# Second attention scan: the mask of layer 1 added by VectorE from PSUM into SBUF, and the column order of both scans changed

## The chip, the cores and the metric

The kernel runs on one core of a Trainium2 chip. The metric is the device time of one execution in microseconds (us). The engines are TensorE (PE, matmuls; PEld is its weight load), VectorE (DVE), ScalarE (ACT), GpSimd (POOL) and SyncE (SP), which here issues all transfers.

## What is computed

Two Perceiver layers act on 64 latents of width 128 with a context of 6272 rows. Each layer is cross-attention to the context with 16 heads of 8, self-attention, and a mixture of experts. Only layer 1's cross-attention has a mask (64 x 6272, the same for all heads). The part that matters, cut from the reference:

```
score = jnp.einsum('bhqd,bhkd->bhqk', q, k) / jnp.sqrt(jnp.float32(dh))
score = jnp.where(mask == 0, jnp.float32(-1000000000.0), score)      # layer 1 only
attn = jax.nn.softmax(score, axis=-1)
out = jnp.einsum('bhqk,bhkd->bhqd', attn, v)
...
x = x + _L0_xattn_ref(ctx_1024, _layernorm(x), ...)
x = x + _L0_attn_ref(...)
x = x + _L0_ffn_ref(...)
x = x + _L1_xattn_ref(_layernorm(x), ctx_1024, ctx_1024, mask, ...)
x = x + _L1_attn_ref(...)
x = x + _L1_ffn_ref(...)
```

## The kernel before

The program is written by hand for each engine. An engine runs its own instructions in the order of the code, and semaphores (`wait_ge`, `then_inc`) tie the engines together. Nothing reorders the work.

**First scan (`pass_a`, `maxima`).** In each layer the context is projected to keys and values, and 25 rounds of matmuls (L698; in layer 1 also the mask, L692) fill PSUM. VectorE reduces each filled pair of banks to row maxima (L401). `shift_parts` then turns the maxima into a shift for the exponent: five small VectorE instructions from SBUF to SBUF (L412 to L416), two matmuls (L718), and a copy from PSUM (L419) that makes `qshift`. TensorE waits for `qshift` before the second scan.

**Second scan (`pass_b`, `exps`).** The context is 49 tiles of 128 rows, taken two at a time in 25 rounds i. `scores(l, i)` writes the shift (L737, four matmuls), in layer 1 the mask (L744, sixteen matmuls), and then keys times queries (L749, eight matmuls). A round fills four PSUM banks, two slots of 128x1024 numbers. ScalarE exponentiates each slot n from PSUM to `probs` (L310), a ring of four. `pv(l, i, s)` multiplies the probabilities with the values (L765, 16 matmuls for each of the two slots). TensorE's order is: scores of round i+1, then the two `pv` of round i. There are three slot positions in PSUM (`slot_bank`), so `scores` of round i waits until the exponentials up to slot 2i-2 are done:

```python
if i >= 1:
    pe.wait_ge(p_ready, NB * l + 2 * i - 1)
```

**Masks.** SyncE brings the mask in four parts into two buffers that lie in the place of the layer 0 expert weights (`mask_raw`), and GpSimd turns each part into 0 or -2^30 as bf16 (L274, `mask_add`). The weights of layer 0's experts follow after the fourth part (L248). This runs during the first scan of layer 0. On GpSimd's queue there are otherwise only six powers for the layer norms (L264) and one memset (L270).

Of the kernel before, what the change touches and what calls it, by code (L numbers as in the profile page):

```python
# [70 lines left out]
                      ("bq1", 1), ("bk1", 1), ("bv1", D), ("b2", D)))  # L71


def perceiver(nc, x_in, ctx_t, mask, b1_in, mats_in, rows_in, cons_in, f0w12, f1w13, f1w2, out):
    ctx = ExitStack()
    with ctx:
        def sb(name, shape, dt=F32):
            return ctx.enter_context(nc.sbuf_tensor(name, shape, dt))

        def sem(name):  # L80
# [46 lines left out]

        b1 = sb("b1", [128, E0 // 2, H0])
        mask_add = sb("mask_add", [128, 2, S], BF16)
        lat_rows = sb("lat_rows", [128, 2, HG, L], BF16)  # L130
        mask_max = sb("mask_max", [128, 2])
        row_open = sb("row_open", [RG, 2])
# [62 lines left out]
        a_ps, a_used = sem("a_ps"), sem("a_used")  # L195
        mpart_ready, shift_ps, shift_ready = sem("mpart_ready"), sem("shift_ps"), sem("shift_ready")
        s_ps, p_ready, pv_done = sem("s_ps"), sem("p_ready"), sem("pv_done")
        mask_ready, open_known, open_ps, open_ready = (sem(n) for n in
            ("mask_ready", "open_known", "open_ps", "open_ready"))
        osb_ready, oT_ps, ao_ready, aoT_ps, aoT_ready, proj_ps = (sem(n) for n in  # L200
            ("osb_ready", "oT_ps", "ao_ready", "aoT_ps", "aoT_ready", "proj_ps"))
        ao_biased = sem("ao_biased")
# [25 lines left out]
        @block.sync  # L228
        def _(sp):
            sp.dma_start(x[:, :], x_in).then_inc(x_in_sem, 16)  # L230
            sp.dma_start(cons[:, :], cons_in).then_inc(cons_in_sem, 16)
            sp.dma_start(mats[:, 0:3 * D], mats_in[:, 0:3 * D]).then_inc(first_mats_sem, 16)
            for n, (a, b) in enumerate(CTX_PIECES):
                sp.dma_start(ctx_all[:, a:b], ctx_t[:, a:b]).then_inc(ctx_in[n], 16)
            sp.dma_start(mats[:, 3 * D:], mats_in[:, 3 * D:]).then_inc(mats_sem, 16)
            sp.dma_start(rows[:, :], rows_in).then_inc(mats_sem, 16)
            sp.dma_start(b1[:, :, :].rearrange("p a n -> p (a n)"), b1_in).then_inc(b1_sem, 16)


# [7 lines left out]
            sp.wait_ge(mask_ready, 4)  # L247
# [12 lines left out]
        @block.gpsimd  # L260
        def _(pool):
            def power(n):
                pool.wait_ge(var_ready, n + 1)
                nc.gpsimd.tensor_tensor(out=rstd[:, :], in0=var_eps[:, :], in1=neg_half[:, :],  # L264
                                        op=ALU.pow).then_inc(rstd_ready, 1)

            nc.gpsimd.memset(neg_half[:, :], -0.5).then_inc(pool_const, 1)
            pool.wait_ge(pool_const, 1)
            power(0)
            nc.gpsimd.memset(vall[:, :].rearrange("p (n d) -> p n d", d=HD + 1)[:, :, HD:HD + 1], 1.0).then_inc(v_ones_ready, 1)  # L270
            for n in range(4):
                half, part = n // 2, n % 2
                pool.wait_ge(raw_in[n % 2], 16 * NRG * (n // 2 + 1))
                nc.gpsimd.tensor_scalar(mask_add[:, half, part * MH:(part + 1) * MH], mask_raw[:, n % 2, :],  # L274
                                        0.0, MASKED, ALU.is_equal, ALU.mult).then_inc(mask_ready, 1)
            for n in range(1, 6):
                power(n)

# [2 lines left out]
        def _(act):  # L281
# [20 lines left out]

            def exps(l):
                for n in range(NB):
                    act.wait_ge(s_ps, NB * l + n + 1)
                    if n >= PRING:
                        act.wait_ge(pv_done, NB * l + n - PRING + 1)
                    b = slot_bank(n)
                    w = W if n // 2 < NT // 2 else W // 2
                    nc.scalar.activation(probs[:, n % PRING, :].rearrange("p (b n) -> p b n", b=2)[:, :, 0:w], PS[:, b:b + 2, 0:w],  # L310
                                         ACT.Exp, scale=SCALE).then_inc(p_ready, 1)

            def sa_exp(s):
# [32 lines left out]
        def _(dve):  # L346
# [62 lines left out]
            def shift_parts(l):  # L409

                dve.wait_ge(a_used, NA * (l + 1))
                link(nc.vector.tensor_reduce(out=negm[:, :, :], in_=row_max[:, :, :, :], axis=AX.X, op=ALU.max, negate=True))  # L412
                link(nc.vector.tensor_copy(mpart[:, :, :, 0], negm[:, :, :]))
                link(nc.vector.tensor_tensor(out=negm_r1[:, :, :], in0=negm[:, :, :], in1=mpart[:, :, :, 0], op=ALU.subtract))
                link(nc.vector.tensor_copy(mpart[:, :, :, 1], negm_r1[:, :, :]))
                nc.vector.tensor_tensor(out=mpart[:, :, :, 2], in0=negm_r1[:, :, :], in1=mpart[:, :, :, 1],  # L416
                                        op=ALU.subtract).then_inc(mpart_ready, 1)
                dve.wait_ge(shift_ps, l + 1)
                nc.vector.tensor_copy(qshift[:, :], PS[:, 7, 0:HG * L]).then_inc(shift_ready, 1)  # L419

            def open_latents():

# [198 lines left out]
            queries(1)  # L621
            maxima(1)
            shift_parts(1)
            finish(1)
            dve.wait_ge(ao_ready, 3)

# [10 lines left out]
        def _(pe):  # L637
# [92 lines left out]
            def scores(l, i):  # L730
                banks = [slot_bank(2 * i + j // 2) + j % 2 for j in range(NRG)]
                tiles = tiles_of(i)
                n = HG * L
                if i >= 1:
                    pe.wait_ge(p_ready, NB * l + 2 * i - 1)
                for j in range(NRG):
                    nc.tensor.matmul(PS[:, banks[j], 0:n * len(tiles)], ones_b[rg(j), :],  # L737
                                     qshift[rg(j), None, :].to_broadcast([RG, len(tiles), n]),
                                     start=True, stop=False, skip_group_check=True)
                if l:  # L740
                    for k, t in enumerate(tiles):
                        for half in range(2):
                            for j in range(NRG):
                                nc.tensor.matmul(PS[:, banks[j], k * n:(k + 1) * n], mask_add[rg(j), half, t * T:(t + 1) * T],  # L744
                                                 lat_rows[rg(j), half, :, :].rearrange("p a l -> p (a l)"),
                                                 start=False, stop=False, skip_group_check=True)
                for k, t in enumerate(tiles):
                    for j in range(NRG):
                        ins = nc.tensor.matmul(PS[:, banks[j], k * n:(k + 1) * n], kall[rg(j), t * T:(t + 1) * T], qa[rg(j), :],  # L749
                                               start=False, stop=True, skip_group_check=True)  # L750
                        if j % 2 == 1 and t == tiles[-1]:
                            ins.then_inc(s_ps, 1)
# [3 lines left out]
            def pv(l, i, s):  # L756
                n = 2 * i + s
                pe.wait_ge(p_ready, NB * l + n + 1)
                parts = ((0, 3), (3, 4))
                for ha, hb in parts:  # L760
                    for k, t in enumerate(tiles_of(i)):
                        for r in range(2):
                            j, g = 2 * s + r, 2 * k + r
                            m = (HD + 1) * (hb - ha)
                            ins = nc.tensor.matmul(  # L765
                                PS[RG * g:RG * g + m, 6, W // 2 * s + ha * L:W // 2 * s + hb * L],
                                vall[:, t * NV + (HG * j + ha) * (HD + 1):t * NV + (HG * j + hb) * (HD + 1)],
                                probs[:, n % PRING, W * r + HG * L * k + ha * L:W * r + HG * L * k + hb * L],
                                start=False, stop=True, skip_group_check=True)
                ins.then_inc(pv_done, 1)  # L770

# [308 lines left out]
```

## Time and profile before

| | us |
|---|---|
| median of 3 runs | 375.51 (374.16 to 378.21) |
| profiled execution, its own time | 374.43 |
| span in the profile | 372.6 |
| TensorE busy | 309.6 (83%) |
| VectorE busy | 176.5 (47%) |
| ScalarE busy | 136.3 (37%) |
| GpSimd busy | 48.0 (13%) |

In the stages the profile shows, in order: the first scan of layer 0 to about 76.5 us, its second scan to about 139, self-attention and experts to about 180, the first scan of layer 1 to about 252, its second scan to 325, and the rest. The time outside the span is 374.43 - 372.6 = 1.8 us.

How the rows below are read. A timeline row is: start us, length us, engine, line, operation, output<-inputs, shape, count, and in brackets the idle time before it and what ended it. Rows of one line give: count, nanoseconds min/median/max, first and last start. A row of a window gives: start:end, length, then busy us and instruction count of PE, PEld, DVE, ACT and POOL, then TensorE's granted clock (1.00 is 2.4 GHz, 0.50 is 1.2 GHz), the DMA share and GB/s.

### The profile page before, as it was taken

To read this page: it belongs to the slowest core of one execution; us is meant where nothing else is said; L and a number is where in the kernel's file an instruction comes from. 1 tells how busy PE (TensorE), PEld (TensorE's weight loads), DVE (VectorE), ACT (ScalarE), POOL (GpSimd) and SP (SyncE) were. 2 spreads that over 40 slices of the span, in tenths; PEclk is the share of its full clock that TensorE was granted. 3 is DMA by queue.
4 is the path that set the end of the run, shared out by engine and by line. 5 is a ranking of instruction groups with operands and counts; after the bars stand their busy time and mean duration, and the time that the engine had idled before them with its cause. 6 is when DMAs were issued, how large, how long until landed. Compare 5 with 4: busy or idle time off the path is not lost.

```text
span 372.6 us, 9077 instructions
## 1 busy us (share of the span) xinstructions
PE 309.6 (83%) x4193; PEld 172.3 (46%) x4195; DVE 176.5 (47%) x267; ACT 136.3 (37%) x173; POOL 48.0 (13%) x16
## 2 busy tenths in 40 slices
PE   2889888769999996678789989967899999956796
PEld 1343333436666663325334434344566666633234
DVE  3699999997000003543588888781000000044554
ACT  0221222237888870001022222214667667600220
POOL 2009999600000000000000000000000000000000
PEclk9999999969999998559899999999999999975599
DMA  7994762370000000000000000019700000000000
GB/s 265 383 212 92 171 136 41 113 339 4 3 4 2 4 2 2 0 0 2 0 2 0 2 0 3 0 45 394 328 4 3 4 4 4 2 0 2 0 0 5
DMA packets 2551, 23.95 MB, mean 64 GB/s; under 512 B 465, under 2 KB 721, under 8 KB 1234
## 3 DMA queue, kind: packets, MB, share of 16 engines
q1 hardware_dynamic: 2514, 23.37, 19.4%
q8 instruction: 33, 0.54, 0.6%
q14 instruction: 4, 0.03, 0.0%
HBM read 23.34 MB, written 0.03 MB: 63 GB/s over the span
## 4 chain that ended last, share of the span: by engine, by line
PE 54%; DVE 22%; ACT 13%; issue 8%; POOL 1%; DMA 1%; POOLq 0%; DVEq 0%; ACTq 0%
DVE row_max L401 16%; PE PS L698 14%; ACT probs L310 12%; PE PS L749 12%; PE PS L737 5%; PE PS L692 4%; PE PS L744 3%; PE PS L922 2%; PE PS L765 2%; PE PS L666 2%; PE PS L859 1%; PE PS L941 1%; PE PS L880 1%; PE PS L932 1%; DVE xn L362 1%
## 5 line engine op out<-in xcount | busy, mean ns | idle before, releaser
L401 DVE TENSOR_REDUCE row_max<-PS 128x2 f32<-128x1024 f32 x96 | 113.1, 1220 | 20.4 <-PE PS L698 19.3
L310 ACT ACTIVATE probs<-PS 128x1024 f32<-128x1024 f32 (+1 forms) x100 | 95.1, 1004 | 43.1 <-PE PS L749 42.9
L698 PE MATMUL PS<-kall,qa 32*128 32x512 f32 (+1 forms) x416 | 56.0, 612 | 9.0 <-DVE row_max L401 7.2
L765 PE MATMUL PS<-probs,vall 128*9 128x64 f32 (+1 forms) x1568 | 54.2, 278 | 0.0
L749 PE MATMUL PS<-qa,kall 32*128 32x256 f32 x784 | 52.8, 384 | 0.0
L765 PEld LDWEIGHTS PS<-probs,vall 128*9 128x9 f32 (+1 forms) x1568 | 36.1, 99 | 25.6 <-issue 9.3
L274 POOL TENSOR_SCALAR mask_add<-region 128x3136 bf16<-128x3136 int32 x4 | 43.0, 10774 | 22.1 <-DMA region<-mask_in 22.1
L264 POOL TENSOR_TENSOR rstd<-var_eps,neg_half 64x1 f32<-64x1 f32 x6 | 3.3, 546 | 276.5 <-DVE var_eps L358 276.5
L749 PEld LDWEIGHTS PS<-qa,kall 32*128 32x128 f32 x784 | 37.6, 190 | 2.7
L435 DVE COPY o_sb<-PS 128x256 f32<-128x256 f32 x4 | 1.5, 417 | 72.0 <-PE PS L765 72.0
L293 ACT ACTIVATE vall<-PS 128x512 f32<-128x512 f32 (+1 forms) x26 | 14.9, 572 | 51.8 <-PE PS L675 51.8
L675 PEld LDWEIGHTS PS<-mats,region 128*128 128x128 f32 x196 | 23.8, 191 | 18.8 <-issue 18.6
L698 PEld LDWEIGHTS PS<-kall,qa 32*128 32x128 f32 x416 | 19.4, 191 | 24.2 <-DVE row_max L401 13.4
L666 PE MATMUL PS<-region,mats 128*128 128x512 f32 (+1 forms) x52 | 30.2, 665 | 0.1
L675 PE MATMUL PS<-mats,region 128*128 128x128 f32 x196 | 28.8, 289 | 0.0
L737 PE MATMUL PS<-qshift,ones_b 32*128 32x512 bf16 (+1 forms) x200 | 20.1, 385 | 9.2 <-ACT probs L310 2.2
L429 DVE COPY open_t<-PS 128x64 f32<-128x64 f32 x1 | 0.2, 223 | 49.1 <-PE PS L784 49.1
L286 ACT ACTIVATE kall<-PS,cons 128x512 f32<-128x512 f32 (+1 forms) x13 | 8.6, 662 | 38.7 <-PE PS L666 38.7
L692 PE MATMUL PS<-mask_add,lat_rows 32*128 32x512 bf16 (+1 forms) x200 | 15.5, 384 | 8.3 <-DVE row_max L401 7.4
L666 PEld LDWEIGHTS PS<-region,mats 128*128 128x128 f32 x52 | 8.4, 202 | 20.0 <-issue 19.9
L288 ACT ACTIVATE kall<-PS 128x512 f32<-128x512 f32 (+1 forms) x13 | 7.4, 572 | 24.8 <-PE PS L666 24.7
L641 PE MATMUL PS<-cons,xn 64*128 64x64 f32 x6 | 2.0, 334 | 17.1 <-DVE xn L362 17.1
(159 smaller groups left out, 207.9 us busy)
## 6 DMA issues: line engine op xcount, KB each, us to landing
region<-mask_in SPq DMA_DIRECT2D x16, 392.0 KB, 12.2
region<-f1w SPq DMA_DIRECT2D x1, 4608.0 KB, 14.5
region<-f0w SPq DMA_DIRECT2D x1, 4096.0 KB, 13.6
region<-f1w SPq DMA_DIRECT2D x1, 2304.0 KB, 19.7
region<-ctx_t SPq DMA_DIRECT2D x1, 1344.0 KB, 10.3
region<-ctx_t SPq DMA_DIRECT2D x1, 1024.0 KB, 7.5
b<-b_in SPq DMA_DIRECT2D x1, 1024.0 KB, 15.7
mats<-mats_in SPq DMA_DIRECT2D x1, 780.0 KB
```

Source lines behind the costliest of these rows:

```text
L274: nc.gpsimd.tensor_scalar(mask_add[:, half, part * MH:(part + 1) * MH], mask_raw[:, n % 2, :], 0.0, MASKED, ALU.is_equal, ALU.mult).then_i ...
L293: nc.scalar.activation(vall[:, t * NV:(t + n) * NV].rearrange("p (n d) -> p n d", d=HD + 1)[:, :, 0:HD], PS[:, 7, 0:n * D].rearrange("p (n ...
L310: nc.scalar.activation(probs[:, n % PRING, :].rearrange("p (b n) -> p b n", b=2)[:, :, 0:w], PS[:, b:b + 2, 0:w], ACT.Exp, scale=SCALE).th ...
L401: nc.vector.tensor_reduce(out=row_max[:, p, 2 * s:2 * s + 2, c], in_=PS[:, b:b + 2, :], axis=AX.X, op=ALU.max).then_inc(a_used, 1)
L666: nc.tensor.matmul(PS[:, 6, 0:b - a], mat[f"wk{l}"], ctx_all[:, a:b], start=True, stop=True).then_inc(k_ps, 1)
L675: ins = nc.tensor.matmul(PS[:, 7, k * D:(k + 1) * D], ctx_all[:, t * T:(t + 1) * T], mat[f"wv{l}"], start=True, stop=True)
L692: nc.tensor.matmul(PS[:, banks[j], 0:n * len(heads)], lat_rows[rg(j), half, 0:2, :].rearrange("p a l -> p (a l)"), mask_add[rg(j), half, N ...
L698: ins = nc.tensor.matmul(PS[:, banks[j], i * n:(i + 1) * n], qa[rg(j), h * 2 * L:(h + 1) * 2 * L], kall[rg(j), a:b], start=not l, stop=Tru ...
L737: nc.tensor.matmul(PS[:, banks[j], 0:n * len(tiles)], ones_b[rg(j), :], qshift[rg(j), None, :].to_broadcast([RG, len(tiles), n]), start=Tr ...
L744: nc.tensor.matmul(PS[:, banks[j], k * n:(k + 1) * n], mask_add[rg(j), half, t * T:(t + 1) * T], lat_rows[rg(j), half, :, :].rearrange("p ...
L749: ins = nc.tensor.matmul(PS[:, banks[j], k * n:(k + 1) * n], kall[rg(j), t * T:(t + 1) * T], qa[rg(j), :], start=False, stop=True, skip_gr ...
L765: ins = nc.tensor.matmul(PS[RG * g:RG * g + m, 6, W // 2 * s + ha * L:W // 2 * s + hb * L], vall[:, t * NV + (HG * j + ha) * (HD + 1):t * ...
```

## The change

Three things are changed.

1. In layer 1's second scan the sixteen mask matmuls of a round are gone. VectorE adds the mask: it reads a slot from PSUM, adds `mask_t` (bf16, context row on the partition) and writes to SBUF (`open_scores`, two buffers in the place of `b1`). ScalarE's exponential reads from there. TensorE's `scores` of layer 1 waits for the add of the slot, not for its exponential.
2. The mask is brought in once more, transposed (`mask_cols`, 1568 KB), after the third of the four parts is converted, and GpSimd converts it by a fifth instruction. The transfer of layer 0's expert weights waits for that one.
3. In both layers the columns of a slot are ordered head, tile, latent in place of tile, head, latent, so that the mask of two tiles can be repeated over heads. The matmuls of `scores` and `pv` have the same sizes with other strides.

```diff
             sp.wait_ge(mask_ready, 4)
-            sp.dma_start(w12, f0w12).then_inc(w0_sem, 16)
...
+            sp.wait_ge(mask_ready, 3)
+            sp.dma_start(mask_raw[:, 0, :], mask_cols).then_inc(raw_in[0], 16)
+            sp.wait_ge(mask_ready, 5)
+            sp.dma_start(w12, f0w12).then_inc(w0_sem, 16)
...
+            pool.wait_ge(raw_in[0], 16 * (2 * NRG + 1))
+            nc.gpsimd.tensor_scalar(mask_t[:, :], mask_raw[:, 0, :], 0.0, MASKED, ALU.is_equal, ALU.mult).then_inc(mask_ready, 1)
             for n in range(1, 6):
                 power(n)
...
             def exps(l):
                 for n in range(NB):
-                    act.wait_ge(s_ps, NB * l + n + 1)
+                    if l:
+                        act.wait_ge(masked_ready, n + 1)
+                        src = open_scores[:, n % 2, 0:2 * w].rearrange("p (b n) -> p b n", b=2)
+                    else:
+                        act.wait_ge(s_ps, n + 1)
+                        src = PS[:, b:b + 2, 0:w]
...
+            def mask_scores():
+                for n in range(NB):
+                    tiles = min(2, NT - 2 * (n // 2))
+                    b = slot_bank(n)
+                    dve.wait_ge(s_ps, NB + n + 1)
+                    if n >= 2:
+                        dve.wait_ge(p_ready, NB + n - 1)
+                    w = HG * L * tiles
+                    nc.vector.tensor_tensor(
+                        out=open_scores[:, n % 2, 0:2 * w].rearrange("p (r a x) -> p r a x", r=2, a=HG),
+                        in0=PS[:, b:b + 2, 0:w].rearrange("p r (a x) -> p r a x", a=HG),
+                        in1=mask_t[:, None, None, 2 * L * (n // 2):2 * L * (n // 2) + L * tiles].to_broadcast([128, 2, HG, L * tiles]),
+                        op=ALU.add).then_inc(masked_ready, 1)
...
             def scores(l, i):
                 if i >= 1:
-                    pe.wait_ge(p_ready, NB * l + 2 * i - 1)
+                    pe.wait_ge(masked_ready if l else p_ready, 2 * i - 1)
...
-                if l:
-                    for k, t in enumerate(tiles):
-                        for half in range(2):
-                            for j in range(NRG):
-                                nc.tensor.matmul(PS[:, banks[j], k * n:(k + 1) * n], mask_add[rg(j), half, t * T:(t + 1) * T],
-                                                 lat_rows[rg(j), half, :, :].rearrange("p a l -> p (a l)"),
-                                                 start=False, stop=False, skip_group_check=True)
                 for k, t in enumerate(tiles):
                     for j in range(NRG):
-                        ins = nc.tensor.matmul(PS[:, banks[j], k * n:(k + 1) * n], kall[rg(j), t * T:(t + 1) * T], qa[rg(j), :],
+                        ins = nc.tensor.matmul(PS[:, banks[j], 0:n * nt].rearrange("p (a t l) -> p a t l", a=HG, t=nt)[:, :, k, :],
+                                               kall[rg(j), t * T:(t + 1) * T], qa[rg(j), :].rearrange("p (a l) -> p a l", a=HG),
                                                start=False, stop=True, skip_group_check=True)
```

GpSimd's queue from its memset to the end, before: four conversions of the mask.

```order
L270 MEMSET vall 128x784
L274 TENSOR_SCALAR mask_add<-region 128x3136 [waits mask_raw_in_even]
L274 TENSOR_SCALAR mask_add<-region 128x3136 [waits mask_raw_in_odd]
L274 TENSOR_SCALAR mask_add<-region 128x3136 [waits mask_raw_in_even]
L274 TENSOR_SCALAR mask_add<-region 128x3136 [waits mask_raw_in_odd]
L264 TENSOR_TENSOR rstd<-var_eps,neg_half 64x1 [waits var_ready] x5
```

The same place after the change.

```order
L274 MEMSET vall 128x784
L278 TENSOR_SCALAR mask_add<-region 128x3136 [waits mask_raw_in_even]
L278 TENSOR_SCALAR mask_add<-region 128x3136 [waits mask_raw_in_odd]
L278 TENSOR_SCALAR mask_add<-region 128x3136 [waits mask_raw_in_even]
L278 TENSOR_SCALAR mask_add<-region 128x3136 [waits mask_raw_in_odd]
L281 TENSOR_SCALAR mask_t<-region 128x3136 [waits mask_raw_in_even]
L268 TENSOR_TENSOR rstd<-var_eps,neg_half 64x1 [waits var_ready] x5
```

A fifth conversion of the same size stands behind the fourth, and nothing was taken away.

TensorE's queue at the start of layer 1's second scan, before: from the clearing of the sums to the first `pv`.

```order
L723 MATMUL PS<-zeros_b 128x512
L737 MATMUL PS<-qshift,ones_b 128x512 [waits shift_ready]
L737 MATMUL PS<-qshift,ones_b 128x512 x3
L744 MATMUL PS<-lat_rows,mask_add 128x256 x16
L749 MATMUL PS<-qa,kall 128x256 x8
L737 MATMUL PS<-qshift,ones_b 128x512 [waits p_ready]
L737 MATMUL PS<-qshift,ones_b 128x512 x3
L744 MATMUL PS<-lat_rows,mask_add 128x256 x16
L749 MATMUL PS<-qa,kall 128x256 x8
L765 MATMUL PS<-probs,vall 27x192 [waits p_ready]
```

The same place after the change.

```order
L750 MATMUL PS<-zeros_b 128x512
L765 MATMUL PS<-qshift,ones_b 128x512 [waits shift_ready]
L765 MATMUL PS<-qshift,ones_b 128x512 x3
L770 MATMUL PS<-qa,kall 128x4x64 x8
L765 MATMUL PS<-qshift,ones_b 128x512 [waits masked_ready]
L765 MATMUL PS<-qshift,ones_b 128x512 x3
L770 MATMUL PS<-qa,kall 128x4x64 x8
L787 MATMUL PS<-probs,vall 27x192 [waits p_ready]
```

The mask matmuls are gone and the second round waits for VectorE's add; `pv` still waits for the exponential. VectorE's queue at the same place, after the change: the 50 adds (under the name `b`, whose place they write) stand between the shift and the copies of the sums; before, those two were neighbours.

```order
L427 TENSOR_TENSOR mpart<-negm_r,mpart 128x8 [waits dve_step]
L430 CAST qshift<-PS 128x256 [waits shift_ps]
L441 TENSOR_TENSOR b<-PS,mask_t 128x1024 [waits s_ps] x2
L441 TENSOR_TENSOR b<-PS,mask_t 128x1024 [waits p_ready,s_ps] x46
L441 TENSOR_TENSOR b<-PS,mask_t 128x512 [waits p_ready,s_ps] x2
L461 COPY o_sb<-PS 128x256 [waits pv_done]
```

## Rows read from the trace of the kernel before

**Rows 1.** The page's fourth part: the chain that ended last, by engine.

```profile
PE 54%; DVE 22%; ACT 13%; issue 8%; POOL 1%; DMA 1%; POOLq 0%; DVEq 0%; ACTq 0%
```

**Rows 2.** Windows view, second scan of layer 1.

```profile
252.40:323.40 71.00, 65.77 (x1626) 44.56 (x1631) 0.42 (x1) 46.57 (x49) 0.00 (x0) 1.00 0.23 94
```

**Rows 3.** Timeline, one steady round of layer 0's second scan.

```profile
102.14 1.94 ACT L310 ACTIVATE probs<-PS 128x1024 f32<-128x1024 f32 x2 [0.44 <-PE PS L749]
...
103.22 0.40 PE L737 MATMUL PS<-qshift,ones_b 32*128 32x512 bf16 x4
...
104.40 0.90 PEld L765 LDWEIGHTS PS<-probs,vall 128*27 128x27 f32 x32 [0.33 <-ACT probs L310]
...
104.52 1.94 ACT L310 ACTIVATE probs<-PS 128x1024 f32<-128x1024 f32 x2 [0.44 <-PE PS L749]
```

**Rows 4.** Timeline, layer 1's second scan: first round, a steady one, the last.

```profile
253.26 0.39 PE L737 MATMUL PS<-qshift,ones_b 32*128 32x512 bf16 x4 [0.52 <-DVE qshift L419]
...
276.16 1.94 ACT L310 ACTIVATE probs<-PS 128x1024 f32<-128x1024 f32 x2 [0.88 <-PE PS L749]
...
278.98 1.94 ACT L310 ACTIVATE probs<-PS 128x1024 f32<-128x1024 f32 x2 [0.88 <-PE PS L749]
...
322.36 0.29 PE L737 MATMUL PS<-qshift,ones_b 32*128 32x256 bf16 x4
...
323.23 1.94 PE L765 MATMUL PS<-probs,vall 128*27 128x192 f32 x48
```

**Rows 5.** Timeline, two reductions in a row and the matmul that waits for the first.

```profile
244.81 2.36 DVE L401 TENSOR_REDUCE row_max<-PS 128x2 f32<-128x1024 f32 x2 [0.52 <-PE PS L698]
...
246.09 0.61 PE L692 MATMUL PS<-mask_add,lat_rows 32*128 32x512 bf16 x8 [0.90 <-DVE row_max L401]
```

**Rows 6.** Rows of single lines: two VectorE adds from PSUM, two ScalarE sources.

```profile
L487 DVE TENSOR_TENSOR scratch<-PS,sa_negm x4: 411/420/425, 154.5 to 339.5; 128x256 f32<-128x256 f32 x4
...
L510 DVE TENSOR_TENSOR probs<-PS,b x4: 690/690/691, 164.4 to 170.6; 128x512 f32<-128x512 f32 x4
...
L317 ACT ACTIVATE probs<-scratch x4: 416/417/418, 155.0 to 340.0; 128x256 f32<-128x256 f32 x4
...
L342 ACT ACTIVATE probs<-PS x9: 383/383/386, 351.2 to 364.5; 128x256 f32<-128x256 f32 x9
```

**Rows 7.** Timeline, end of layer 0's first scan: shift parts, first matmul after them.

```profile
75.15 0.18 DVE L413 CAST mpart<-negm 128x8 bf16<-128x8 f32 x1
75.37 0.17 DVE L414 TENSOR_TENSOR negm_r<-negm,mpart 128x8 f32<-128x8 f32 x1
...
76.93 0.40 PE L737 MATMUL PS<-qshift,ones_b 32*128 32x512 bf16 x4 [0.52 <-DVE qshift L419]
```

**Rows 8.** Timeline of GpSimd and VectorE, and the row of line 362.

```profile
4.26 1.48 POOL L270 MEMSET vall<- 128x784 f32 x1
...
4.35 1.48 DVE L362 TENSOR_SCALAR xn<-x,mu_var,rstd 64x128 f32<-64x128 f32 x1 [0.45 <-POOL rstd L264]
...
27.85 43.03 POOL L274 TENSOR_SCALAR mask_add<-region 128x3136 bf16<-128x3136 int32 x4 [22.11 <-DMA region<-mask_in]
...
L362 DVE TENSOR_SCALAR xn<-x,mu_var,rstd x6: 337/338/1480, 4.3 to 347.2; 64x128 f32<-64x128 f32 x6
```

**Rows 9.** Windows where the clock fell and rose, and round 2's first matmul.

```profile
77.00:78.00 1.00, 1.00 (x16) 0.84 (x20) 1.00 (x1) 0.00 (x0) 0.00 (x0) 0.62 1.21 524
...
84.00:85.00 1.00, 1.00 (x28) 0.78 (x22) 1.00 (x1) 0.41 (x1) 0.00 (x0) 0.97 0.00 0
...
84.17 0.40 PE L737 MATMUL PS<-qshift,ones_b 32*128 32x512 bf16 x4
```

**Rows 10.** Timeline, the longer of two holes in layer 1's second scan.

```profile
268.97 0.39 PE L737 MATMUL PS<-qshift,ones_b 32*128 32x512 bf16 x2 [0.87 <-issue]
```

**Rows 11.** Page, part 6, transfers: size, microseconds from issue to landing.

```profile
region<-f0w SPq DMA_DIRECT2D x1, 4096.0 KB, 13.6
...
region<-ctx_t SPq DMA_DIRECT2D x1, 1344.0 KB, 10.3
```

More of the change, by code:

```diff
@@ L71, with perceiver @@
                       ("bq1", 1), ("bk1", 1), ("bv1", D), ("b2", D)))
-def perceiver(nc, x_in, ctx_t, mask, b1_in, mats_in, rows_in, cons_in, f0w12, f1w13, f1w2, out):
+def perceiver(nc, x_in, ctx_t, mask, mask_cols, b1_in, mats_in, rows_in, cons_in, f0w12, f1w13, f1w2, out):
     ctx = ExitStack()
@@ L129, in perceiver @@
         mask_add = sb("mask_add", [128, 2, S], BF16)
+        mask_t = sb("mask_t", [128, NT * L], BF16)
+        open_scores = b1[:, :, :].rearrange("p a n -> p (a n)").rearrange("p (b n) -> p b n", b=2)
         lat_rows = sb("lat_rows", [128, 2, HG, L], BF16)
@@ L197, in perceiver @@
         s_ps, p_ready, pv_done = sem("s_ps"), sem("p_ready"), sem("pv_done")
-        mask_ready, open_known, open_ps, open_ready = (sem(n) for n in
-            ("mask_ready", "open_known", "open_ps", "open_ready"))
+        mask_ready, masked_ready, open_known, open_ps, open_ready = (sem(n) for n in
+            ("mask_ready", "masked_ready", "open_known", "open_ps", "open_ready"))
         osb_ready, oT_ps, ao_ready, aoT_ps, aoT_ready, proj_ps = (sem(n) for n in
@@ L304, in exps @@
                 for n in range(NB):
-                    act.wait_ge(s_ps, NB * l + n + 1)
+                    b = slot_bank(n)
+                    w = W if n // 2 < NT // 2 else W // 2
+                    if l:
[4 more added lines that the diff above has]
+                        src = PS[:, b:b + 2, 0:w]
                     if n >= PRING:
                         act.wait_ge(pv_done, NB * l + n - PRING + 1)
-                    b = slot_bank(n)
-                    w = W if n // 2 < NT // 2 else W // 2
-                    nc.scalar.activation(probs[:, n % PRING, :].rearrange("p (b n) -> p b n", b=2)[:, :, 0:w], PS[:, b:b + 2, 0:w],
+                    nc.scalar.activation(probs[:, n % PRING, 0:2 * W].rearrange("p (b n) -> p b n", b=2)[:, :, 0:w], src,
                                          ACT.Exp, scale=SCALE).then_inc(p_ready, 1)
@@ L419, in shift_parts @@
                 nc.vector.tensor_copy(qshift[:, :], PS[:, 7, 0:HG * L]).then_inc(shift_ready, 1)
+            def mask_scores():
+                for n in range(NB):
+                    tiles = min(2, NT - 2 * (n // 2))
+                    b = slot_bank(n)
+                    dve.wait_ge(s_ps, NB + n + 1)
[7 more added lines that the diff above has]
+                        op=ALU.add).then_inc(masked_ready, 1)
             def open_latents():
@@ L623, in _ @@
             shift_parts(1)
+            mask_scores()
             finish(1)
@@ L732, in scores @@
                 tiles = tiles_of(i)
-                n = HG * L
+                n, nt = HG * L, len(tiles)
                 if i >= 1:
-                    pe.wait_ge(p_ready, NB * l + 2 * i - 1)
+                    pe.wait_ge(masked_ready if l else p_ready, 2 * i - 1)
                 for j in range(NRG):
-                    nc.tensor.matmul(PS[:, banks[j], 0:n * len(tiles)], ones_b[rg(j), :],
-                                     qshift[rg(j), None, :].to_broadcast([RG, len(tiles), n]),
+                    nc.tensor.matmul(PS[:, banks[j], 0:n * nt].rearrange("p (a t l) -> p a t l", a=HG, t=nt), ones_b[rg(j), :],
+                                     qshift[rg(j), :].rearrange("p (a l) -> p a l", a=HG)[:, :, None, :].to_broadcast([RG, HG, nt, L]),
                                      start=True, stop=False, skip_group_check=True)
-                if l:
-                    for k, t in enumerate(tiles):
-                        for half in range(2):
-                            for j in range(NRG):
-                                nc.tensor.matmul(PS[:, banks[j], k * n:(k + 1) * n], mask_add[rg(j), half, t * T:(t + 1) * T],
-                                                 lat_rows[rg(j), half, :, :].rearrange("p a l -> p (a l)"),
-                                                 start=False, stop=False, skip_group_check=True)
                 for k, t in enumerate(tiles):
                     for j in range(NRG):
-                        ins = nc.tensor.matmul(PS[:, banks[j], k * n:(k + 1) * n], kall[rg(j), t * T:(t + 1) * T], qa[rg(j), :],
+                        ins = nc.tensor.matmul(PS[:, banks[j], 0:n * nt].rearrange("p (a t l) -> p a t l", a=HG, t=nt)[:, :, k, :],
+                                               kall[rg(j), t * T:(t + 1) * T], qa[rg(j), :].rearrange("p (a l) -> p a l", a=HG),
                                                start=False, stop=True, skip_group_check=True)
@@ L767, in pv @@
                                 vall[:, t * NV + (HG * j + ha) * (HD + 1):t * NV + (HG * j + hb) * (HD + 1)],
-                                probs[:, n % PRING, W * r + HG * L * k + ha * L:W * r + HG * L * k + hb * L],
+                                probs[:, n % PRING, W * r:W * r + HG * L * len(tiles_of(i))]
+                                .rearrange("p (a t l) -> p a t l", a=HG, t=len(tiles_of(i)))[:, ha:hb, k, :],
                                 start=False, stop=True, skip_group_check=True)
@@ L1057 @@
         "mask_in": a["mask_Bx1xSxS2_ik1"][0, 0],
+        "mask_cols": a["mask_Bx1xSxS2_ik1"][0, 0].T.reshape(NT, T, L).transpose(1, 0, 2).reshape(T, NT * L),
         "b1_in": np.broadcast_to(a["L0_ffn_b1"].reshape(E0 // 2, 2, 1, H0), (E0 // 2, 2, L, H0))
```

1 line of the change is left out of this document (removed).

## Prediction

> **What bounds the kernel now.** I read the chain that ended last first: TensorE has 54% of it, VectorE 22%, ScalarE 13% [rows 1]. These are shares over stages with different limits, so the stage of the change is read for itself. The window over layer 1's second scan shows TensorE busy 65.77 of 71 us at full clock, VectorE at 0.42, ScalarE at 46.57 [rows 2]. So TensorE has the work there and VectorE is free. The timeline tells what sets the pace. In layer 0's second scan, which has no mask, a round takes 104.52 - 102.14 = 2.38 us [rows 3]. It is a loop: the first exponential of a round starts at 102.14, the next scores start at 103.22 when it ends (1.08 later), and the next exponential starts 104.52 - 103.22 = 1.30 after that. 1.08 + 1.30 = 2.38. The `pv` matmuls run inside this loop. In layer 1 the round is 278.98 - 276.16 = 2.82 us [rows 4]; the 0.44 more is the mask's matmuls between shift and scores. With 24 rounds between the first scores and the last, removing them without any price would bring 24 x 0.44 = 10.6 us. That is what one hopes for from the change. Two things take it back.
>
> **Part 1: the round of layer 1 after the change.** The new round has VectorE in it, and I add up two loops.
>
> The short loop: scores to the add 1.30 [rows 3], the add, and from its end to the next scores. An add of 128x1024 from PSUM isn't in the trace; two smaller ones are, 420 ns for 256 columns with a repeated second operand and 690 for 512 with a plain one [rows 6]. The step is 270 ns for 256 columns, so 1024 take 690 + 540 = 1230 ns. The reduction of the same size agrees: two in a row last 2.36, and the matmul waiting for the first starts 246.09 - 244.81 = 1.28 after its start [rows 5]. The short loop is 1.30 + 1.28 = 2.58 to 2.60 us. Two adds in a row take 2 x 1.14 = 2.28 (2.36 less one of 1.22), so VectorE itself isn't the bound.
>
> The long loop goes over two rounds. TensorE's order is scores of round i+1, `pv` of slot 2i, `pv` of slot 2i+1, scores of round i+2, and the second `pv` now has to wait for an exponential that comes one add later. Before, the second exponential began 0.92 after the first and was over in time. Now: scores to first add 1.30; second add starts 1.14 later; it takes 1.23 and 0.06 to release ScalarE (the 1.28 of [rows 5] again); exponential to `pv` 1.08, and 0.03 more because it reads SBUF (417 against 383 ns, [rows 6]); 16 `pv` matmuls 0.45, half of the 0.90 for 32 [rows 3]. Sum 1.30 + 1.14 + 1.23 + 0.06 + 1.11 + 0.45 = 5.29 for two rounds, 2.65 for one. The long loop wins, and I take 2.65. Bounds: 2.58 (short loop alone) and 2.72 (adds 1.28 apart, not 1.14).
>
> The saving is 24 x (2.82 - 2.65) = 4.1 us; by the bounds 2.4 to 5.8. The end of the scan gets a stage longer. Before, the last scores start at 322.36 and the last `pv` ends at 323.23 + 1.94 = 325.17, 2.8 later [rows 4]. After, the last slots (half size) pass through an add and then an exponential: add starts at 0.93, two half adds 0.61 + 0.73, exponential 0.6, `pv` 0.3 and the drain 0.2, together 3.4. Price 0.6. The scan before also has two holes in which TensorE waited for nothing the profile shows, one of 0.87 [rows 10]; all in all the 24 rounds take 322.36 - 253.26 = 69.1 against 24 x 2.82 = 67.7, so the holes cost 1.4 [rows 4]. They lie under the transfer of layer 1's expert weights. The new round has fewer instructions and about 0.4 us of waiting in it, so I let half of the 1.4 be hidden: -0.7, bounds 0 and -1.4. Part 1: -4.1 + 0.6 - 0.7 = **-4.2**, from -1.8 to -6.6.
>
> **Part 2: the fifth conversion on GpSimd.** GpSimd's four conversions run without a gap from 27.85 for 43.03 us, to 70.88, 10.76 each [rows 8]. The fifth starts there if its data is in. Its transfer is issued at the end of the third, 60.1, with 1568 KB. At the rate of the 4096 KB transfer it lands 5.2 us later, at the rate of the 1344 KB one (which had others ahead) 12.0 [rows 11]: 65.3 or 72.1. So the fifth conversion runs from 70.88 to 81.64, or at the latest from 72.1 to 82.9. Before, GpSimd was idle from 70.88 on. Under that time lie `shift_parts` of layer 0: the cast L413 at 75.15 and the subtraction L414 at 75.37, both from SBUF to SBUF, and TensorE's second scan starts at 76.93 behind them [rows 7].
>
> Does GpSimd hold them up? One place in the trace answers. The layer norm's L362, from SBUF to SBUF, takes 338 ns in five of its six executions. The first starts at 4.35 while GpSimd's memset (4.26 to 5.74) runs, takes 1.48 and ends at 5.83, 0.09 after the memset [rows 8]. It was held for as long as GpSimd's instruction ran. The reductions of the first scan ran beside the conversions and were not held, but they read PSUM. L413 and L414 are of the kind of L362. If they are held, L413 ends at 81.64 + 0.09 = 81.73 in place of 75.33, and all that follows moves by **+6.4**; nothing covers it, since TensorE has run out of work. Bounds: 0 (not held), 7.6 (late landing).
>
> The Trainium skill ("SBUF — State Buffer", "Who interferes with whom" and "SBUF: two separate sides") speaks against the change here: the port pair that VectorE and GpSimd share is an exclusive lock, held for a whole instruction, and wanted by a VectorE instruction in a two-port mode or, against a GpSimd instruction that reads SBUF, by one with two SBUF inputs. L362's 1.48 us agrees. By that page the cast and the subtraction are both held, the sum is the one above; without the rule and the row it would be the second rival's.
>
> In layer 1 GpSimd is idle at this place, so nothing is held there.
>
> **Part 3: TensorE's clock and the weights' transfer.** Before, the granted clock fell to 1.2 GHz at about 77.4 (0.62 over 77 to 78) after TensorE had been without work, and was back at 84.03 (0.97 over 84 to 85) [rows 9]. The first two rounds of layer 0's scan took 84.17 - 76.93 = 7.24 [rows 7, 9] against 4.76 at full clock. That price is already paid. After the change TensorE has no work for 6.4 us more, starts at the low clock and needs again about two rounds of work. I take 0; a round at the low clock costs 7.24 / 2 - 2.38 = 1.2 more, so the bounds are -1.2 and +1.2. The expert weights of layer 0 (4096 KB) start at 81.6 and not 70.9, landing 13.6 later at 95 [rows 11]; they are needed after 160, so that costs nothing itself. But they now lie under TensorE's second scan as layer 1's weights do (6912 KB, 1.4 us of holes). By size: 1.4 x 4096 / 6912 = **+0.8**, bounds 0 and 1.4.
>
> **Part 4: column order.** Same matmuls, same columns, runs of 64 numbers in place of 256. No row shows such a stride; the shapes and counts stay, so 0. TensorE's scores are in the loop of both scans, so a cost would show in layer 0's 2.38: 0.05 us on it would be 2.4 over both. Extra waits on VectorE's queue touch nobody: behind the adds stand the copies of the sums, which wait for the last `pv` anyway.
>
> **The sum.** -4.2 + 6.4 + 0 + 0.8 + 0 = +3.0. Against the profiled execution: 374.43 + 3.0 = 377.4. That execution lies 1.1 below the median of the runs, so the forecast is 375.5 + 3.0 = 378.5.
>
> **The rivals.**
> *A. GpSimd doesn't hold VectorE.* For it: the row that speaks for holding is a memset and a larger instruction; L413 and L414 have 8 columns, and no conversion ran beside such a one. Against it: 1.48 in place of 0.34 is plain. Then +0.8 - 4.2 = -3.4: 372.1, from 370 to 374.5.
> *B. The add is slower than 1.23 and the scan of layer 1 loses too.* The add counts once as distance and once as length in the long loop: at 1.23 + x the loop is 5.29 + 2x, and it reaches the old 2.82 at x = 0.18, an add of 1.41. Above that the scan gets slower than before. For it: the add's second operand is bf16 with two repeated dimensions and it waits on two semaphores. Against: the repeated operand of L487 costs nothing [rows 6]. At 1.5: 24 x 0.10 + 0.6 + 6.4 + 0.8 = +10, 385.7; from 383 on.
> *C. The wanted case:* layer 1 falls to layer 0's 2.38 and nothing is held: -9.5, 366. It would need the second `pv` not to wait for a later exponential, and the sums above leave 3% for it.
>
> **How the numbers follow.** My forecast (held, layer 1 gains 2 to 6) has 0.76, and goes from 375.0 to 382.0; A has 0.15, B 0.06, C 0.03. The range must leave out at most 2 in 10: 371.5 to 382.5 leaves out B, C and the ends of the others. A run of this kernel tells a change from none at about 1%, 3.8 us. My forecast lies at +3.0 with a spread of some 2, so 0.30 of its 0.76 is slower by more than 1%, 0.45 within, 0.01 faster; A gives 0.08 faster and 0.07 same; B is slower, C faster. Sum: faster 0.12, same 0.52, slower 0.36.
>
> **What would show it.** Held: L413 or L414 of layer 0 lasts over 6 us and ends with GpSimd's fifth conversion at about 81.7, TensorE's scan begins near 83.3, and the same lines in layer 1 last 0.18. Layer 1's round: 2.65, adds of 1.23, TensorE waiting before the second `pv` for the exponential and not before the scores; if it waits before the scores at 2.58, the short loop rules. Layer 0's round stays 2.38; if not, the column order costs. I am wrong if the fifth conversion and the shift don't meet, or if the add isn't near 1.23.

## The result and the profile after

| | before | after |
|---|---|---|
| median of the runs | 374.30 (31 runs) | 377.81 (31 runs) |
| ratio, 95% interval | | 1.0086 (1.0067 to 1.0105) |
| profiled execution / its span | 374.43 / 372.6 | 377.85 / 376.1 |
| VectorE busy | 176.5 | 240.8 |
| GpSimd busy | 48.0 | 58.8 |

The change makes the kernel slower by 0.9%, 3.2 us by the ratio. The forecast was +3.0. The ratios here leave out executions more than 1.5% above the fastest of the same kernel: three of the 31 after, and in experiment 1 the profiled one. The small number is the sum of a large loss and a large gain, and both can be read.

The loss is at the end of layer 0's first scan. The timeline of the kernel after shows there GpSimd's last two conversions and VectorE's shift parts. Line 278 is the fourth conversion and 281 the fifth, line 424 is the cast that was L413, line 425 the subtraction that was L414, and 765 TensorE's first shift matmul of the second scan:

```profile
60.57 10.77 POOL L278 TENSOR_SCALAR mask_add<-region 128x3136 bf16<-128x3136 int32 x1
...
71.32 10.77 POOL L281 TENSOR_SCALAR mask_t<-region 128x3136 bf16<-128x3136 int32 x1
...
75.59 6.55 DVE L424 CAST mpart<-negm 128x8 bf16<-128x8 f32 x1
82.12 0.35 SPq L252 DMA_DIRECT2D region<-f0w  x1
82.17 0.17 DVE L425 TENSOR_TENSOR negm_r<-negm,mpart 128x8 f32<-128x8 f32 x1
...
83.82 0.61 PE L765 MATMUL PS<-qshift,ones_b 32*128 32x512 bf16 x4 [0.52 <-DVE qshift L430]
```

A cast of eight numbers per partition lasts 6.55 us. It ends at 75.59 + 6.55 = 82.14, and GpSimd's instruction at 71.32 + 10.77 = 82.09. In layer 1, where GpSimd is idle, the same line takes 0.18. The row of the line shows both:

```profile
L424 DVE CAST mpart<-negm x2: 185/3366/6546, 75.6 to 258.3; 128x8 bf16<-128x8 f32 x2
```

TensorE starts layer 0's second scan at 83.82 in place of 76.93 [rows 7], 6.89 later: 6.37 is the cast (6.55 in place of 0.18), 0.44 had come before (the cast starts at 75.59, not 75.15), and 0.08 lies between the cast and the scan, where two matmuls took 0.37 in place of 0.27.

The gain is in layer 1's second scan. The window over it (columns as in the windows before) shows TensorE with less work and VectorE with 59.61 us of it [rows 2]:

```profile
258.00:329.00 71.00, 59.86 (x1278) 38.16 (x1279) 59.61 (x57) 51.91 (x50) 0.00 (x0) 1.00 0.25 102
```

The timeline of its first matmul, of two of its rounds, and of its last scores:

```profile
260.09 0.40 PE L765 MATMUL PS<-qshift,ones_b 32*128 32x512 bf16 x4 [0.52 <-DVE qshift L430]
...
262.68 0.40 PE L765 MATMUL PS<-qshift,ones_b 32*128 32x512 bf16 x4 [1.32 <-DVE b L441]
...
263.98 2.35 DVE L441 TENSOR_TENSOR b<-PS,mask_t 128x1024 f32<-128x1024 f32 x2 [0.23 <-PE PS L770]
...
265.24 2.19 ACT L321 ACTIVATE probs<-b 128x1024 f32<-128x1024 f32 x2 [0.40 <-DVE b L441]
265.46 0.10 PEld L765 LDWEIGHTS PS<-qshift,ones_b 32*128 32x128 bf16 x4
265.46 0.39 PE L765 MATMUL PS<-qshift,ones_b 32*128 32x512 bf16 x4
...
267.48 0.64 PE L787 MATMUL PS<-probs,vall 128*27 128x192 f32 x16 [0.19 <-ACT probs L321]
...
268.05 0.40 PE L765 MATMUL PS<-qshift,ones_b 32*128 32x512 bf16 x4
...
324.56 0.29 PE L765 MATMUL PS<-qshift,ones_b 32*128 32x256 bf16 x4
```

From shift matmul to shift matmul it is 2.78 and 2.59 in turn, 5.37 for two rounds, and so through the scan: the last starts at 324.56, (324.56 - 260.09) / 24 = 2.69 for one, against 2.82 before [rows 4]. The loop can be walked through these rows: scores at 262.68, first add 263.98, second add 1.13 later (265.11), its exponential at 265.24 + 1.13 = 266.37, the second `pv` at 267.48, where TensorE had waited 0.19 for ScalarE, and the scores after the next at 268.05. Before the scores at 265.46 and at 268.05 there is no wait, as there is before the second ones of the scan (1.32 at 262.68); the wait is before the `pv`.

The span's difference of 3.5 us, put together from the two traces: start of layer 0's second scan +6.89; its 24 rounds 59.68 against 59.61, +0.07; from there to the start of layer 1's second scan -0.13; its 24 rounds 64.47 against 69.10, -4.63; from the last scores to the end 51.54 against 50.24, +1.30.

### The profile page after: what moved, and what is told of

It reads as the page before. It is cut to its first block, busy times and chain, and to the rows that moved or that the text cites. A ratio compares the mean times of both kernels' runs of the same rounds, so it can differ in the third digit from the quotient of the medians.

```text
span 376.1 us, 8393 instructions
## 1 busy us (share of the span) xinstructions
PE 301.5 (80%) x3801; PEld 164.7 (44%) x3803; DVE 240.8 (64%) x317; ACT 140.7 (37%) x173; POOL 58.8 (16%) x17
## 4 chain that ended last, share of the span: by engine, by line
PE 48%; DVE 30%; ACT 11%; issue 9%; DMA 1%; POOL 1%; SPq 0%; POOLq 0%; DVEq 0%; ACTq 0%
DVE row_max L412 16%; PE PS L725 13%; ACT probs L321 10%; PE PS L770 9%; DVE b L441 7%; PE PS L719 4%; PE PS L765 4%; PE PS L787 3%; PE PS L945 2%; DVE mpart L424 2%; PE PS L693 2%; PE PS L882 1%; DMA region<-ctx_t 1%; PE PS L964 1%; PE PS L903 1%
## 5 line engine op out<-in xcount | busy, mean ns | idle before, releaser
L787 PE MATMUL PS<-probs,vall 128*9 128x64 f32 (+1 forms) x1568 | 59.2, 278 | 7.7 <-ACT probs L321 7.7
L441 DVE TENSOR_TENSOR b<-PS,mask_t 128x1024 f32<-128x1024 f32 (+1 forms) x50 | 57.9, 1198 | 9.4 <-PE PS L770 8.9
L321 ACT ACTIVATE probs<-b 128x1024 f32<-128x1024 f32 (+1 forms) x50 | 51.9, 1040 | 18.7 <-DVE b L441 16.9
L321 ACT ACTIVATE probs<-PS 128x1024 f32<-128x1024 f32 (+1 forms) x50 | 47.5, 1004 | 23.3 <-PE PS L770 23.3
L770 PEld LDWEIGHTS PS<-qa,kall 32*128 32x128 f32 x784 | 39.6, 190 | 3.1
```

The costliest lines, as they stand in the source:

```text
L321: nc.scalar.activation(probs[:, n % PRING, 0:2 * W].rearrange("p (b n) -> p b n", b=2)[:, :, 0:w], src, ACT.Exp, scale=SCALE).then_inc(p_r ...
L441: nc.vector.tensor_tensor(out=open_scores[:, n % 2, 0:2 * w].rearrange("p (r a x) -> p r a x", r=2, a=HG), in0=PS[:, b:b + 2, 0:w].rearran ...
L770: ins = nc.tensor.matmul(PS[:, banks[j], 0:n * nt].rearrange("p (a t l) -> p a t l", a=HG, t=nt)[:, :, k, :], kall[rg(j), t * T:(t + 1) * ...
L787: ins = nc.tensor.matmul(PS[RG * g:RG * g + m, 6, W // 2 * s + ha * L:W // 2 * s + hb * L], vall[:, t * NV + (HG * j + ha) * (HD + 1):t * ...
```

## The experiments

**1. The fifth conversion started later.** One wait is added on GpSimd:

```diff
             pool.wait_ge(raw_in[0], 16 * (2 * NRG + 1))
+            pool.wait_ge(shift_ready, 1)
             nc.gpsimd.tensor_scalar(mask_t[:, :], mask_raw[:, 0, :], ...
```

> The changed kernel, with one wait more: GpSimd starts the fifth conversion only when layer 0's shift is copied (shift_ready), so it no longer meets shift_parts. Theory (VectorE is held by GpSimd's instruction): the cast of line 424 lasts 0.18 in both layers, layer 0's second scan starts 6.4 us sooner, and the time falls by 6.4 against the changed kernel, to 371.4, which is 2.9 (0.8%) below the kernel before. Rival (the cast waited for something else, such as the extra transfer at that time): the cast stays long or the stall moves, and the time stays near 377.8.

Measured: 370.85 median, before on the same chip 373.73, ratio 0.9906 (0.9875 to 0.9937). The timeline (line numbers are one higher than in the kernel after):

```profile
75.30 0.18 DVE L425 CAST mpart<-negm 128x8 bf16<-128x8 f32 x1
...
77.08 0.39 PE L766 MATMUL PS<-qshift,ones_b 32*128 32x512 bf16 x4 [0.30 <-DVE qshift L431]
...
77.17 10.78 POOL L282 TENSOR_SCALAR mask_t<-region 128x3136 bf16<-128x3136 int32 x1 [5.24 <-DVE qshift L431]
```

The cast is back at 0.18 and TensorE starts at 77.08. The conversion runs beside a VectorE reduction from SBUF (the mask's maximum, 76.94 to 90.15), which still takes 13.21. From 1.0086 to 0.9906 are 6.7 us, where 6.4 were expected: the loss is where it was said to be, and one wait turns the change into a gain.

**2. The fifth conversion alone.** The kernel before, with the transfer of `mask_cols` and the fifth conversion as in the change, and nothing else; its result isn't used.

```diff
-            sp.wait_ge(mask_ready, 4)
+            sp.wait_ge(mask_ready, 3)
+            sp.dma_start(mask_raw[:, 0, :], mask_cols).then_inc(raw_in[0], 16)
+            sp.wait_ge(mask_ready, 5)
             sp.dma_start(w12, f0w12).then_inc(w0_sem, 16)
...
+            pool.wait_ge(raw_in[0], 16 * (2 * NRG + 1))
+            nc.gpsimd.tensor_scalar(mask_t[:, :], mask_raw[:, 0, :], 0.0, MASKED, ALU.is_equal, ALU.mult).then_inc(mask_ready, 1)
```

> The kernel before, with only the second mask transfer and GpSimd's fifth conversion added; nobody uses its result. Theory: the first cast of layer 0's shift lasts 6.5 us and ends with the conversion, and the time is 374.3 + 6.4 = 380.8 (ratio 1.017). Rival (the stall comes from the other parts of the change): 374.3.

Measured: 382.61 median against 373.73, ratio 1.0213 (1.0162 to 1.0265). The stall is there without the rest of the change. The loss is 8.0 us by the ratio; the 1.017 expected lies near the lower end of the interval. The timeline, a window in layer 1's second scan, and the starts of three of its rounds:

```profile
71.18 10.77 POOL L280 TENSOR_SCALAR mask_t<-region 128x3136 bf16<-128x3136 int32 x1
...
74.08 7.92 DVE L418 CAST mpart<-negm 128x8 bf16<-128x8 f32 x1
...
83.69 0.61 PE L742 MATMUL PS<-qshift,ones_b 32*128 32x512 bf16 x4
```

```profile
262.00:266.00 4.00, 2.88 (x36) 1.69 (x32) 0.00 (x0) 1.41 (x2) 0.00 (x0) 0.50 1.02 442
```

```profile
270.27 0.40 PE L742 MATMUL PS<-qshift,ones_b 32*128 32x512 bf16 x4
...
273.09 0.39 PE L742 MATMUL PS<-qshift,ones_b 32*128 32x512 bf16 x4
...
275.91 0.40 PE L742 MATMUL PS<-qshift,ones_b 32*128 32x512 bf16 x4
```

In this execution the first scan was 1.1 us sooner (cast at 74.08 and not 75.15), and the cast lasted the longer for it: 7.92, ending at 82.00, with the conversion's end at 81.95. What counts is when GpSimd is done. TensorE started at 83.69, 6.8 later than before. The span is 9.9 longer than before, and the other 3.1 us go mostly with the clock. In layer 1's second scan the granted clock is at its lower level at the start (0.50), which it isn't in the kernel before, and the first two rounds take 4.30 and 4.60 in place of 2.82, 3.3 more together. Layer 0's rounds take 0.8 more. Against that, the holes of 1.4 are gone: the rounds from 270.27 on take 2.82. The other four executions are 1.6 to 2.4 us shorter than this one, at a mean granted clock of 0.910 to 0.919 and not 0.897, so this one is not typical; how their 8 us of loss divide isn't shown.

**3. The column order alone.** The kernel before, with the slots' columns in the new order in `scores` and `pv`, and the mask matmuls kept:

```diff
-                        ins = nc.tensor.matmul(PS[:, banks[j], k * n:(k + 1) * n], kall[rg(j), t * T:(t + 1) * T], qa[rg(j), :],
+                        ins = nc.tensor.matmul(PS[:, banks[j], 0:n * nt].rearrange("p (a t l) -> p a t l", a=HG, t=nt)[:, :, k, :],
+                                               kall[rg(j), t * T:(t + 1) * T], qa[rg(j), :].rearrange("p (a l) -> p a l", a=HG),
```

> The kernel before, with only the columns of a slot ordered head, tile, latent in both layers; the mask stays in matmuls with the new stride. Theory (runs of 64 numbers cost TensorE nothing): rounds of 2.38 in layer 0 and 2.82 in layer 1, ratio 1.000. Rival: a cost of 0.05 us or more in a round, 2.4 us or more in all (ratio above 1.006).

Measured: 374.07 against 373.73, ratio 1.0003 (0.9972 to 1.0035). In its trace the steady rounds are 2.38 in layer 0 and 2.82 in layer 1. The order costs nothing that can be measured.

**4. The second `pv` behind the next scores.** On top of experiment 1, for layer 1 only:

```diff
                     if i + 1 < NPAIR:
                         scores(l, i + 1)
-                    for s in range(2):
-                        pv(l, i, s)
+                    if l and i >= 1:
+                        pv(l, i - 1, 1)
+                    pv(l, i, 0)
+                    if not l or i + 1 == NPAIR:
+                        pv(l, i, 1)
```

> The first experiment's kernel, and in layer 1's second scan the pv of a round's second slot is issued after the next scores and not before them. Theory (the pace of layer 1 is the loop over two rounds through the second add, its exponential and the second pv): that loop is cut, the loop scores, add, scores remains, and the round falls from 2.69 to 2.58 with every round alike; 24 x 0.11 = 2.6 us, 368.8 in all. Rival (VectorE's add or ScalarE bounds the round): it stays 2.69 and the time 371.4.

Measured: 368.16 against 373.73, ratio 0.9841 (0.9803 to 0.9880). The median is 2.7 us below that of experiment 1 on the same chip. A round in the timeline:

```profile
264.50 0.40 PE L766 MATMUL PS<-qshift,ones_b 32*128 32x512 bf16 x4 [0.32 <-DVE b L442]
...
265.81 2.36 DVE L442 TENSOR_TENSOR b<-PS,mask_t 128x1024 f32<-128x1024 f32 x2 [0.23 <-PE PS L771]
...
267.09 0.39 PE L766 MATMUL PS<-qshift,ones_b 32*128 32x512 bf16 x4 [0.32 <-DVE b L442]
```

Every round is 2.58 to 2.59, and now TensorE waits before the scores, for the add: 1.31 from the scores to the add and 1.28 from there to the next scores. The short loop rules. So the pace of the kernel after was the loop over two rounds, not VectorE's rate: the adds and exponentials are the same here.

**5. The first cast made by a reduction.** The shift's first cast becomes a maximum over one element:

```diff
-                link(nc.vector.tensor_copy(mpart[:, :, :, 0], negm[:, :, :]))
+                link(nc.vector.tensor_reduce(out=mpart[:, :, :, 0], in_=negm[:, :, :, None], axis=AX.X, op=ALU.max))
```

> The changed kernel, with the first cast of the shift (line 424) made by a reduction over a dimension of one element, which writes the same numbers. Theory (GpSimd's conversion holds VectorE instructions of certain kinds, a cast from SBUF to SBUF and one with two SBUF inputs): the reduction takes about 0.2 us, and the subtraction behind it (line 425, two SBUF inputs) is held to the conversion's end in its place, over 6 us; TensorE's second scan starts at the same time as in the changed kernel. Rival 1 (only one-input casts are held): the subtraction takes 0.17 and the second cast (line 426) is held. Rival 2 (any access of VectorE to SBUF is held while GpSimd reads it): the reduction is held as the cast was. The time stays at 377.8 in all three; the rows tell.

Measured: one time, 377.24 (before on this chip 374.2). The timeline:

```profile
70.20 10.77 POOL L281 TENSOR_SCALAR mask_t<-region 128x3136 bf16<-128x3136 int32 x1
```

```profile
74.84 0.19 DVE L424 TENSOR_REDUCE mpart<-negm 128x8 bf16<-128x8 f32 x1
75.06 3.15 DVE L425 TENSOR_TENSOR negm_r<-negm,mpart 128x8 f32<-128x8 f32 x1
78.25 2.77 DVE L426 CAST mpart<-negm_r 128x8 bf16<-128x8 f32 x1
```

The reduction isn't held; rival 2 falls. The subtraction is held, so rival 1 falls too. But it is let go at 78.21, before the conversion ends (80.97), and not at the end, as the theory had it. The cast behind it is held for the rest, to 81.02. No expectation had that.

**6. Three buffers for the masked scores.** On top of experiment 4, the third buffer in `scratch`, and the add waits for the exponential three slots back:

```diff
+        def opened(n):
+            return scratch[:, 0:2 * W] if n % 3 == 2 else open_scores[:, n % 3, :]
...
-                    if n >= 2:
-                        dve.wait_ge(p_ready, NB + n - 1)
+                    if n >= 3:
+                        dve.wait_ge(p_ready, NB + n - 2)
```

> The fourth experiment's kernel with three SBUF buffers for the masked scores in place of two (the third in the place of the self-attention's scratch). Theory (two buffers cost only at the scan's end, where the last add waited for the last but two exponentials): rounds stay 2.58, the last pv ends 0.3 to 0.4 us sooner after the last scores (4.3 to 3.9), time 367.8. Rival (the adds' buffers take part in the pace): rounds below 2.58, and more than 1 us gained.

Measured: 368.10 against 374.20, ratio 0.9826 (0.9767 to 0.9886). Rounds stay 2.58. From the last scores to the end of the last `pv` (318.11 + 1.67) it is 3.89 against 4.30 in experiment 4.

```profile
315.89 0.29 PE L769 MATMUL PS<-qshift,ones_b 32*128 32x256 bf16 x4 [0.32 <-DVE b L445]
...
318.11 1.67 PE L791 MATMUL PS<-probs,vall 128*27 128x192 f32 x32 [0.48 <-ACT probs L325]
```
The expected 0.4 us can be seen in the trace and not in the time: the two kernels' intervals overlap.

**7. Both casts made by reductions.** As in 5, and the second cast (line 426) likewise.

> The changed kernel with both casts of the shift (lines 424 and 426) made by reductions over one element. In the fifth experiment the reduction was not held, the subtraction with two SBUF inputs was held 3.15 us and let go 2.8 us before the conversion's end, and the cast behind it was held to the very end. Theory (an instruction with two SBUF inputs is let go before the end of GpSimd's conversion, only a cast waits for all of it): the subtraction ends some 2.8 us before the conversion, the second subtraction is not held again, TensorE's second scan starts 2.8 us sooner and the time is 377.8 - 2.8 = 375.0. Rival (the point at which it was let go was chance, and the second subtraction or a reduction is held in turn): the shift ends with the conversion and the time stays at 377.8.

Measured: 375.48 (before on this chip 374.57), ratio 1.0023 (0.9991 to 1.0055), against 1.0086 of the kernel after: 2.4 us less, with 2.8 expected. The timeline:

```profile
72.72 10.77 POOL L281 TENSOR_SCALAR mask_t<-region 128x3136 bf16<-128x3136 int32 x1
...
77.30 3.43 DVE L425 TENSOR_TENSOR negm_r<-negm,mpart 128x8 f32<-128x8 f32 x1
80.77 0.19 DVE L426 TENSOR_REDUCE mpart<-negm_r 128x8 bf16<-128x8 f32 x1
80.99 0.20 DVE L427 TENSOR_TENSOR mpart<-negm_r,mpart 128x8 bf16<-128x8 f32 x1
```

The subtraction is let go at 80.73, 8.01 after the conversion's start. In experiment 5 it was 78.21 - 70.20 = 8.01 as well. So in both the subtraction with two SBUF inputs is held to the same point, 8.0 of the conversion's 10.77 us; a cast was held to the end in all three executions in which one met the conversion, and the second subtraction, after that point, runs in 0.20 beside GpSimd. What happens at 8.0 us isn't shown.

## Why the prediction was right

Term by term, the forecast against the two traces: the held cast +6.4 and +6.37; the rounds of layer 1 -4.1 and -3.2; its holes -0.7 and -1.4; the end of the scan +0.6 and +1.3; the transfer under layer 0's scan +0.8 and +0.07; in no term, +0.4 (0.44 + 0.08 - 0.13). The sums are +3.0 and +3.5. The mechanism of the two large terms was right. That the sum came out so close is in part luck: the rounds and the end cost 1.6 us more than forecast, the two terms on holes 1.4 us less. The absolute number, 378.5 against 377.81, started from a median of three runs (375.5), which lay 1.2 above that of 31.

**The held cast (+6.4).** Measured 6.37 in the profile, and 6.7 by taking it away in experiment 1. The step rested on one row of the trace before, L362's 1.48 us beside a memset [rows 8], and on where GpSimd's fifth conversion would lie. Both held: the transfer of `mask_cols`, issued at 60.62, landed in 6.6 us, within 5.2 to 12.0, and the conversion began at 71.32 without a gap behind the fourth. That L414 would be held in the same way as L413 was not right, as experiments 5 and 7 show. Experiment 2 shows that this part alone makes the loss. By the Trainium skill ("SBUF — State Buffer", "Who interferes with whom") the loser is blocked fully for the whole instruction. The cast agrees with it (end of the conversion plus 0.05). The subtraction doesn't: 8.0 of 10.77 us. The measurement decides; in the kernel after it changes nothing, since the cast comes first.

**The round of layer 1 (2.65).** Measured 2.69. The mechanism was right: experiment 4 cuts the long loop and the round falls to the 2.58 of the short one. Of the terms, 1.30, 1.14, 1.23, 0.06 and 1.11 were measured as 1.30, 1.13, 1.22, 0.04 and 1.11. The mis-sized one is the last, 0.45 for sixteen `pv` matmuls, taken as half of 32 without a wait: from the second `pv` to the scores it is 268.05 - 267.48 = 0.57. That is 0.06 a round, 1.4 us; with the small ones the other way the rounds came out 0.9 us over the forecast.

**The holes and the weights' transfer (+0.8 and -0.7).** Wrong both, and both in the same direction, by 0.7 us each. Layer 0's rounds stay 2.38 under the transfer of its expert weights; the price was 0. The step that failed is the price of a transfer taken by its size. Layer 1's second scan has no hole any more, -1.4. Both lie within the bounds; why the holes vanished in layer 1 and didn't come in layer 0 wasn't tested. Experiment 3, which keeps the mask's matmuls, has them still (rounds of 3.37 and 4.16 in place of 2.82 near 261 and 267). But experiment 2 keeps these matmuls too, and its three rounds from 270.27 take 2.82 each while the weights' transfer runs (issued at 258.72, landing 20.2 us later). In the kernel before the holes began 11.6 and 17.4 us after that issue, and these three rounds span 11.5 to 20.0 us after it. The transfer and the mask's matmuls together don't always make a hole, and the cause stays open.

**The end of the scan (+0.6).** Measured +1.30: 4.11 from the last scores to the last `pv` against 2.81. The estimate let the last add start at once. It waited for an exponential, since there are two buffers; 0.4 of the 0.7 missing is that, as far as experiment 6 tells, which has experiment 4's order.

```profile
326.63 0.69 DVE L441 TENSOR_TENSOR b<-PS,mask_t 128x512 f32<-128x512 f32 x1 [0.44 <-ACT probs L321]
327.36 0.63 ACT L321 ACTIVATE probs<-b 128x512 f32<-128x512 f32 x1 [0.30 <-DVE b L441]
328.04 0.63 PE L787 MATMUL PS<-probs,vall 128*27 128x192 f32 x8 [0.31 <-ACT probs L321]
```

**The clock (0).** In the profile of the kernel after the first two rounds of layer 0 take 91.14 - 83.82 = 7.32 against 7.24. Right there, but experiments 2 and 4 show how loose this is: the third round of experiment 2 still took 2.90, and in experiment 4 the second took 2.38, since the clock was back a round sooner, at full level from 79 to 80 us:

```profile
79.00:80.00 1.00, 0.40 (x8) 0.39 (x12) 1.00 (x1) 1.00 (x2) 1.00 (x1) 1.00 0.00 0
```

The 77.4 at which the prediction lets the clock fall is a misreading: 0.62 over 77 to 78 puts it at 77.24. Nothing hangs on it.

**The column order (0).** Confirmed by experiment 3.

**The rivals.** A (not held) is refuted by the cast's row and by experiment 1. It is the rival that the prediction means where it says "the second rival's". B would have needed an add of 1.41; it took 1.22. C is refuted, but experiments 1 and 4 get part of it: with both repairs the change brings -1.6%, and the rounds then go at the short loop's 2.58, not at 2.38.

## What to carry to other kernels

Before putting work on an engine that "is idle", look at what runs on its neighbour at that time: a long GpSimd instruction can hold a tiny VectorE one until it ends, and here a single such row in the old trace, with the times at which the two would meet, was enough to price it. When a stage is put into a pipeline, write out every loop through the in-order queues, also those over two rounds; here the pace came from a wait in front of the second `pv`, and moving that one behind the next scores gave 2.7 us. If a change comes out near zero, undo its parts one by one: this one was 6.7 us lost and some 3.5 won.

## What the runs showed of the hardware

- A VectorE cast from SBUF to SBUF was held until 0.05 us after the end of GpSimd's conversion, though alone it takes 0.18: 6.55 and 7.92 us, and 2.77 in experiment 5, where it started late. A subtraction with two SBUF inputs was held until 8.01 us after the start of a conversion of 10.77, twice. A reduction from SBUF (0.19 for 8 numbers, 13.21 for 12544) was not held and the conversion was not longer beside it (10.78).
- An add of 128x1024 from PSUM plus a bf16 operand repeated over two dimensions, written to SBUF, takes 1.22 us, and two follow each other by 1.13. The exponential takes 1.06 from SBUF against 1.02 from PSUM.
- The start of layer 1's second scan comes after 2.3 us in which TensorE has nothing to do. In seven of the nine profiles the rounds behind it go at 2.4 GHz from the first; in those of experiments 1 and 2 the granted clock was at 1.2 GHz there and the first two rounds took 3.65 and 4.11, and 4.30 and 4.60. Experiment 1's profiled execution took 375.12, its median being 370.85; these two rounds are 2.4 us longer in it than in the kernel after (7.76 against 5.37). What decides between the two isn't shown.
